# Sorting tokens by expert ahead of layer 0's feed-forward, in a four-layer gated cross-attention kernel

### Which function is being tuned?

```python
# layer 0, feed-forward: every token goes to one of 8 experts (top 1)
def _L0_ffn_ref(x, W1, b1, W2, b2, Wr, br):      # W1: 8 x 128 x 512, W2: 8 x 512 x 128
    routing_logits = (x @ Wr + br) / TEMPERATURE
    routing_probs = jax.nn.softmax(routing_logits, axis=-1)
    indices = jnp.argmax(routing_probs, axis=-1)
    out = jnp.zeros_like(x)
    for i in range(num_experts):
        mask = (indices == i).astype(x.dtype)[..., None]
        xi = x * mask
        h = jax.nn.relu(xi @ W1[i] + b1[i])
        out = out + (h @ W2[i] + b2[i])
    return out
...
# layers 1 and 2, attention (both of this form, with a mask, and biases on q, k, v)
attn = jax.nn.softmax(scores, axis=-1)
out = jnp.einsum('bhqk,bhkd->bhqd', attn, v)
...
x = x + jnp.tanh(g_ffn[0]) * _L0_ffn_ref(_layernorm(x, axis=-1), ...)
```

### What was edited?

Routing and the masked feed-forward of layer 0 are replaced by three blocks. `plan_sparse` computes the logits, picks each token's expert, counts the tokens of each expert, gives every token a slot in a list sorted by expert in which each expert starts on a multiple of 256, and turns the list into row numbers; meanwhile the normalised tokens are written to HBM, a row each. `experts_sparse` runs 23 tiles of 256 slots: for each tile GpSimd issues five indexed transfers (the expert's weights, 128 rows of 4,112 bytes; two times 128 token rows of 512 bytes; two times 128 result rows out), and both products are plain float32 matmuls. `collect_sparse` reads the result rows, transposes them and adds them to `x`. The weights are copied into rows in HBM during layer 0's attention (`load_sparse0`). In `attention_small`, `invert` and what follows it run two steps later, and two groups are left for the end where one was.

```diff
@@ -240,13 +240,12 @@
 def load_moe0(sp, k, d):
-    load_expert0(sp, k, d, 0, k.m0_in)
...
@@ -886,7 +885,7 @@
     def finished(b):
-        return b // 4 - 1 if b % 4 == 3 and b >= 7 else None
+        return b // 4 - 2 if b % 4 == 1 and b >= 9 else None
@@ -1064,6 +1063,7 @@
                     multiply_values(b - 1, (2, 3))
                 if finished(b) is not None:
                     multiply_out(finished(b))
+            multiply_out(NG - 2)
             multiply_out(NG - 1)
@@ -1126,8 +1126,9 @@
                     add_output(finished(b))
-            normalise(NG - 1)
-            add_output(NG - 1)
+            for g in (NG - 2, NG - 1):
+                normalise(g)
+                add_output(g)
@@ -1178,8 +1179,8 @@
                         exponentials(b, j)
-                if b % 4 == 2 and b >= 6:
-                    invert(b // 4 - 1)
+                if b % 4 == 0 and b >= 8:
+                    invert(b // 4 - 2)
                 for j in PAIRS[0]:
                     if 0 <= b < B:
                         exponentials(b, j)
@@ -1187,6 +1188,7 @@
                     copy_result(b - 1)
                 if finished(b) is not None:
                     copy_output(finished(b))
+            copy_output(NG - 2)
             invert(NG - 1)
             copy_output(NG - 1)
...
+TS = 256
+SH = TS // P
+def sparse_tiles(picks):
+    return (picks * T) // TS + E - 1
+def sparse_layout(k, nt):
+    at = 0
+    def carve(n):
+        nonlocal at
+        at += n
+        return k.work[:, at - n:at]
+    k.sp_token, k.sp_source, k.sp_expert = (carve(n).bitcast(I32) for n in (nt * SH, nt * SH, nt))
+    k.sp_relu_b, k.sp_base = carve(E * J), carve(1)
+    k.sp_w2 = carve(E * J * P)
+    return carve
+def plan_sparse(nc, k, name, nt, loads):
...
+    stage = [carve(GT) for _ in range(G)]
...
+        @block.scalar
+        def _(act):
+            act.wait_ge(k.m0_in, k.m0_n)
+            act.activation(k.sp_relu_b, k.b1_0[:, :], ACT.Relu).then_inc(rb_ready, 1)
+            for g in range(G):
+                act.wait_ge(turned, g + 1)
+                act.activation(stage[g], k.bank[2 + g % 4], ACT.Copy).then_inc(stored_copy, 1)
+        @block.tensor
+        def _(pe):
+            pe.wait_ge(k.m0_in, k.m0_n)
+            for b in range(B):
+                ins = pe.matmul(k.bank[0][:, b * E:(b + 1) * E], k.xn_t[:, b * P:(b + 1) * P], k.wr0[:, :], start=True, stop=True)
+            ins.then_inc(logits, 1)
+            pe.wait_ge(upper_ready, 2)
+            pe.matmul(k.bank[1][:, 0:P], k.mean[:, :], upper, start=True, stop=True).then_inc(iota_done, 1)
+            for g in range(G):
+                wait_past(pe, stored_copy, g - 3)
+                for i in range(TPG):
+                    at = g * GT + i * P
+                    ins = pe.transpose(k.bank[2 + g % 4][:, i * P:(i + 1) * P], k.xn_t[:, at:at + P], k.ident[:, :])
+                ins.then_inc(turned, 1)
+            pe.wait_ge(hot_ready, 1)
+            pe.matmul(k.bank[6][:, 0:B * E], upper, flat(hot), start=True, stop=True)
+            pe.matmul(k.bank[7][:, 0:B * E], k.mean[:, :], flat(hot), start=True, stop=True).then_inc(counted, 1)
+            for q in range(4):
+                pe.wait_ge(places_ready, q + 1)
+                for b in range(8 * q, 8 * q + 8):
+                    ins = pe.matmul(k.bank[1][:, 0:NH], low[:, b, :], high[:, b, :], start=b == 0, stop=b == B - 1)
+            ins.then_inc(tokens_done, 1)
...
+            def step(ins):
+                nonlocal n
+                n += 1
+                ins.then_inc(small, 1)
+                dve.wait_ge(small, n)
+            dve.wait_ge(iota_done, 1)
+            step(dve.tensor_scalar(iota, k.bank[1][:, 0:P], float(P), None, ALU.mult))
+            step(dve.tensor_reduce(part, upper, AX.X, ALU.add))
+            step(dve.tensor_scalar(part, part, -1.0, float(P - 1), ALU.mult, ALU.add))
+            dve.wait_ge(logits, 1)
+            step(dve.tensor_tensor(la, three(k.bank[0][:, 0:B * E]), each(k.br0[:, :], B), ALU.add))
+            step(dve.tensor_reduce(s1, la, AX.X, ALU.max))
+            step(dve.tensor_tensor(la, la, over(s1, E), ALU.is_equal))
+            step(dve.tensor_tensor(lb, la, each(k.iota[:, :], B), ALU.mult))
+            step(dve.tensor_reduce(s2, lb, AX.X, ALU.min))
+            dve.tensor_tensor(hot, each(k.iota[:, :], B), over(s2, E), ALU.is_equal).then_inc(hot_ready, 1)
+            step(dve.tensor_scalar(value, iota[:, 0:B], float(P), part, ALU.mult, ALU.add))
+            step(dve.tensor_scalar(value, value, 1.0, None, ALU.add))
+            dve.wait_ge(counted, 1)
+            step(dve.tensor_scalar(flat(tot), k.bank[7][:, 0:B * E], float(P), None, ALU.mult))
+            src, dst, d_ = tot, ca, 1
+            while d_ < B:
+                dve.tensor_copy(dst[:, 0:d_, :], src[:, 0:d_, :]).then_inc(small, 1)
+                n += 1
+                step(dve.tensor_tensor(dst[:, d_:, :], src[:, d_:, :], src[:, 0:B - d_, :], ALU.add))
...
+            step(dve.tensor_reduce(te, full, AX.X, ALU.add))
...
+            ends = a_
+            step(dve.tensor_tensor(base, ends, te, ALU.subtract))
+            step(dve.tensor_scalar(base, base, float(TS), None, ALU.mult))
+            step(dve.tensor_tensor(owner, each(ends, nt), over(iota[:, 0:nt], E), ALU.is_le))
+            step(dve.tensor_reduce(ex, owner, AX.X, ALU.add))
+            step(dve.tensor_scalar(ex, ex, float(E - 1), float(P), ALU.min, ALU.mult))
+            step(dve.tensor_scalar(ex, ex, part, None, ALU.add))
+            step(dve.tensor_copy(k.sp_expert, ex))
+            step(dve.tensor_tensor(pos, three(k.bank[6][:, 0:B * E]), cum, ALU.add))
+            step(dve.tensor_tensor(pos, pos, tot, ALU.subtract))
+            step(dve.tensor_tensor(pos, pos, each(base, B), ALU.add))
+            step(dve.tensor_tensor(pos, pos, hot, ALU.mult))
+            step(dve.tensor_reduce(slot, pos, AX.X, ALU.add))
+            step(dve.tensor_copy(si, slot))
+            step(dve.tensor_scalar(sj, si, 7, None, ALU.arith_shift_right))
+            step(dve.tensor_copy(hi, sj))
+            step(dve.tensor_scalar(lo, hi, -float(P), None, ALU.mult))
+            step(dve.tensor_tensor(lo, lo, slot, ALU.add))
+            step(dve.tensor_tensor(high, over(hi, NH), each(iota[:, 0:NH], B), ALU.is_equal))
+            step(dve.tensor_tensor(high, high, over(value, NH), ALU.mult))
+            for q in range(4):
+                some = slice(8 * q, 8 * q + 8)
+                dve.tensor_tensor(low[:, some, :], over(lo[:, some], P), each(iota, 8), ALU.is_equal).then_inc(places_ready, 1)
+            dve.wait_ge(tokens_done, 1)
+            step(dve.tensor_scalar(tok, k.bank[1][:, 0:NH], 1.0, None, ALU.subtract))
+            step(dve.tensor_scalar(none, tok, 0.0, None, ALU.is_lt))
+            step(dve.tensor_scalar(part, part, 1.0, None, ALU.add))
+            step(dve.tensor_scalar(spare, none, part, None, ALU.mult))
+            step(dve.tensor_tensor(spare, spare, tok, ALU.add))
+            step(dve.tensor_copy(k.sp_source, spare))
+            step(dve.tensor_scalar(spare, iota[:, 0:NH], float(P), part, ALU.mult, ALU.add))
+            step(dve.tensor_scalar(spare, spare, float(T), None, ALU.add))
+            step(dve.tensor_tensor(none, none, spare, ALU.mult))
+            step(dve.tensor_tensor(tok, tok, none, ALU.add))
+            step(dve.tensor_copy(k.sp_token, tok))
+def experts_sparse(nc, k, name, nt):
...
+    NW, NX = 3, 3
...
+        @block.gpsimd
+        def _(pool):
+            def fetch(t):
+                if t >= NW:
+                    pool.wait_ge(y_done, t - NW + 1)
+                    pool.wait_ge(bias_ready, 2 * (t - NW + 1))
+                pool.indirect_dma_start(wt[t % NW], None, k.sp_w_d[:, :],
+                                        bass.IndirectOffsetOnAxis(k.sp_expert[:, t:t + 1], 0)).then_inc(w_in[t % NW], 16)
+                if t >= NX:
+                    pool.wait_ge(tr_done, t - NX + 1)
+                for s in range(SH):
+                    at = t * SH + s
+                    pool.indirect_dma_start(xs[t % NX][:, s * P:(s + 1) * P], None, k.sp_x_d[:, :],
+                                            bass.IndirectOffsetOnAxis(k.sp_source[:, at:at + 1], 0)).then_inc(x_in[t % NX], 16)
+            def put(t):
+                pool.wait_ge(y_ready, t + 1)
+                for s in range(SH):
+                    at = t * SH + s
+                    pool.indirect_dma_start(k.sp_y_d[:, :], bass.IndirectOffsetOnAxis(k.sp_token[:, at:at + 1], 0),
+                                            ys[t % 2][:, s * P:(s + 1) * P], None).then_inc(y_out[t % 2], 16)
+            for t in range(nt):
+                fetch(t)
+                if t >= 2:
+                    put(t - 2)
+            put(nt - 2)
+            put(nt - 1)
+            for i in range(2):
...
+        @block.tensor
+        def _(pe):
+            def turn(t):
```

(248 more changed lines are left out.)

### What does the profiler show before the change?

One profiled execution on the slowest core, in us unless ns is written; L12 is line 12 of the kernel. 1 busy time (PEld: TensorE's weight loads), 2 busy tenths in 40 slices (PEclk: granted clock), 3 DMA queues, 4 the chain that ended last, 5 costly groups with the idle time before them and its releaser, 6 DMA issues. The chain is left out here.

```text
span 3803.3 us, 77715 instructions
## 1 busy us (share of the span) xinstructions
PE 3420.9 (90%) x26495; PEld 2687.8 (71%) x26590; DVE 2512.9 (66%) x4490; ACT 2483.6 (65%) x6381; POOL 514.4 (14%) x767
## 2 busy tenths in 40 slices
PE   7999988999876679779999989999899998889998
PEld 5888866777554345458888868888688886557776
DVE  4777758888454545367777757777566665567776
ACT  4777766888444424455555557777577776759997
POOL 2222210000111100100101012222122221001000
PEclk8999999999898689889999989999899999979999
DMA  3000000000222042100000000000000000000000
GB/s 87 1 0 0 0 1 17 12 11 1 72 67 54 16 112 57 47 17 9 17 8 9 0 7 0 0 0 0 1 1 0 0 0 0 1 12 12 17 6 22
DMA packets 92367, 65.92 MB, mean 17 GB/s; under 512 B 39896, under 2 KB 77472, under 8 KB 92192
## 3 DMA queue, kind: packets, MB, share of 16 engines
q1 hardware_dynamic: 92192, 63.59, 6.3%
HBM read 44.68 MB, written 18.89 MB: 17 GB/s over the span
## 5 line engine op out<-in xcount | busy, mean ns | idle before, releaser
L1651 DVE TENSOR_TENSOR f_h_lo<-f_h,f_h_hi 128x512 fp32r<-128x512 f32 x832 | 594.2, 717 | 173.3 <-ACT f_h_hi L1606 163.0
L1604 ACT ACTIVATE f_h<-score,b 128x512 f32<-128x512 f32 x544 | 377.8, 694 | 75.1 <-PE score L1507 50.3
L1606 ACT ACTIVATE f_h_hi<-score,b 128x512 fp32r<-128x512 f32 x544 | 375.9, 691 | 0.0
L1505 PE MATMUL score<-f_x_hi,f_w_hi 128*128 (+1 forms) x832 | 351.4, 422 | 15.3 <-DVE f_x_lo L1624 15.3
L1505 PE MATMUL bank<-f_h_hi,f_w_hi 128*128 128x512 f32 x832 | 326.6, 393 | 1.4 <-DVE f_h_lo L1651 1.0
L1507 PE MATMUL score<-f_x_lo,f_w_hi 128*128 (+1 forms) x832 | 327.1, 393 | 0.0
L1506 PE MATMUL score<-f_x_hi,f_w_lo 128*128 (+1 forms) x832 | 325.6, 391 | 0.0
L1507 PE MATMUL bank<-f_h_lo,f_w_hi 128*128 128x512 f32 x832 | 324.4, 390 | 0.0
L1506 PE MATMUL bank<-f_h_hi,f_w_lo 128*128 128x512 f32 x832 | 323.5, 389 | 0.0
L1596 ACT ACTIVATE f_silu<-score 128x512 f32<-128x512 f32 x256 | 153.2, 599 | 220.5 <-PE score L1507 220.3
L749 ACT ACTIVATE work_layer<-work_layer 128x128 f32<-128x128 f32 x512 | 199.1, 397 | 123.1 <-DVE work_layer L695 123.1
(11 more groups left out here) (337 smaller groups left out, 8461.6 us busy)
## 6 DMA issues: line engine op xcount, KB each, us to landing
qk_rows<-work_layers SPq DMA_DIRECT2D x16, 512.0 KB, 4.6
work_layers<-qk_rows SPq DMA_DIRECT2D x128, 64.0 KB
o_rows<-work_layers SPq DMA_DIRECT2D x128, 64.0 KB
work_layers<-o_rows SPq DMA_DIRECT2D x32, 256.0 KB, 3.0
raw_experts<-in_L_ffn_W SPq DMA_DIRECT2D x16, 256.0 KB, 3.0
raw_experts<-in_L_ffn_We SPq DMA_DIRECT2D x16, 256.0 KB, 2.9
work_layer<-in_x SPq DMA_DIRECT2D x8, 256.0 KB, 3.5
work_layer<-in_ctx SPq DMA_DIRECT2D x8, 256.0 KB, 3.7
```

Of the source, the lines that this page charges most:

```text
L1505: pe.matmul(bank, wh[:, at:at + P], hi, start=first, stop=False)
L1604: act.activation(slot(h, j % NH), HBANK[j], fn, bias=f.b1[:, at:at + 1]).then_inc(h_ready, 1)
L1606: act.activation(slot(hh, j), HBANK[j], fn, bias=f.b1[:, at:at + 1]).then_inc(hi_ready, 1)
L1651: dve.tensor_tensor(slot(hl, j), slot(h, j % NH), slot(hh, j).bitcast(F32), ALU.subtract).then_inc(lo_ready, 1)
```

### What were the times without the change?

| quantity | value |
|---|---|
| time, median of 3 runs | 3806.25 us (3804.93 to 3808.74) |
| the profiled execution's own time | 3804.99 us |
| its span in the profile | 3803.3 us |
| busy: PE, VectorE, ScalarE, GpSimd | 90%, 66%, 65%, 14% of the span |
| routing and layer 0's feed-forward | from 561.0 to 967.5 us of the span |
| small attentions of layers 1 and 2 | about 986 to 1230 us and 1322 to 1610 us |

### Faster or slower?

Run time went down by 2.6%.

The kernel takes 3707.2 us (median of 4 runs, 3705.35 to 3710.81) against 3806.78 us before (4 runs, 3804.93 to 3808.74): a ratio of 0.9739, 95% interval 0.9723 to 0.9756. The profiled execution's span is 3703.6 us, 99.7 us less than the 3803.3 us of before.

| stretch, from start to start | before | after | difference |
|---|---|---|---|
| up to the end of the normalisation ahead of the feed-forward | 559.0 | 556.7 | -2.3 |
| layer 0: routing and feed-forward, up to the next normalisation | 409.8 | 357.7 | -52.1 |
| layer 1: normalisations and attention | 284.4 | 248.5 | -35.9 |
| layer 1: int8 product | 47.5 | 47.6 | +0.1 |
| layer 2: normalisations and attention | 330.4 | 323.4 | -7.0 |

A forecast was written before the change was run, and what follows sets the result against it. GpSimd's ordered loop was taken to bound layer 0's new feed-forward: tiles 288 us, planning 50, filling 8, collecting 18, in sum 364, 42 less than before. With 25 us from the attentions, likeliest 3739 us, range 3640 to 3825.

The forecast's parts named there:

- That TensorE would cease to be the limit, and GpSimd's ordered loop take its place: Layer 0's feed-forward: TensorE needs 88 us for all tiles, so GpSimd's in-order loop bounds it, 23 turns, 288 us.
- The terms of a tile: Layer 0's tile loop: 6.0 + 3.0 + 0.5 + 2.1 us, up to 2 more at low clock, about 12.5.
- Planning and collecting: Layer 0, around the tiles: planning some 50 us, from logits, transposes and short VectorE steps; collecting 18 us.
- Replaced stretch in all: Layer 0's routing and feed-forward: 406.5 us go, 364 us come, 42 us less.
- The small attentions: Two small attentions: two steps later the sums are there, so ScalarE's 54.5 us wait shrinks; 25 us gained from both.
- The way to a slower kernel: Layer 0's tile loop: an indexed issue costs 2.2 us, not 1.2; turn 17.5 us, kernel 3854 us; chance of slower 0.15.

### Why was the prediction right, and which terms were off?

The main cause of the 99.6 us is two gains that add up. In layer 0's feed-forward, TensorE's dense work over all tokens (371 us busy of 379 us) gave way to 23 tiles of sorted tokens, which took 12.0 us each in a loop of waits between GpSimd and TensorE: 52 to 55 us less. In the two small attentions, ScalarE's wait for sums that are on their way through DMA fell from 54.5 to 6.4 us, and with it TensorE's wait behind ScalarE: 43 to 44 us less. With the sorted feed-forward alone the kernel took 3750.45 us, with the later inversion alone 3761.13 us, against 3804.93 us for the kernel before in the same comparison; together they took 3707.2 us against 3806.78 us.

The forecast of 3739 us was 67 us less than before. Both gains were put too low: 42 us for layer 0, where 53 came, and 25 us for the attentions, where 43 came.

- **That TensorE would cease to be the limit, and GpSimd's ordered loop take its place: right.** Dense work fell from 32,768 to 5,888 token rows (18%), TensorE's busy time in the tiles to 152 us, but the 406.5 us of routing and feed-forward fell only to 353 us (561 to 914 us of the span). GpSimd runs in order and waited 141.6 us in all for results that ScalarE could copy only when TensorE had done a product standing behind the very rows that GpSimd had fetched just before. With five buffers for weights and rows instead of three nothing changed (3708.79 us); with five buffers and the results sent one tile later the kernel took 3587.79 us, a tile 6.5 us. With five buffers, the place of the results among the five issues held back 121 us.
- **The terms of a tile: a near sum, in part by luck.** The forecast was 12.5 us: five issues at 1.2 us, 3.0 us of landing, 0.5 for the copy, 2.1 for transposes and second product, about 1 for a low clock. In a tile read from the timeline the five issues took 6.1 us (0.95 to 0.99 us each with 0.30 us between them), 1.5 us passed from the end of the last issue until its rows had landed, transposes and second product took 4.1 us (755.49 to 759.59 us, at a granted clock of 0.50, the 1.2 GHz level), and the copy with the gaps around it 0.7 us. The landing was put 1.5 us too high, the products with the clock 1.1 us too low, and these two errors hid each other. The mean tile took 12.0 us.
- **Planning and collecting: right.** 50 and 18 us were forecast, 49 and 18 us were measured. Of planning, 30.9 us are TensorE at a clock of 0.57; VectorE's own instructions are 22.9 us.
- **Replaced stretch in all:** 42 us less were forecast and 53.5 us came. 10 of the 11 us between them are the tiles: 286 us, with the filling of the loop, where 288 + 8 were forecast.
- **The small attentions: the mechanism right, the size off.** The term that was mis-sized is this: ScalarE waits 54.5 us for the sums, TensorE waited for ScalarE 25.7 us in the first attention, and "I expect 25 us from both". The kernel with this part alone gained 43.8 us. In the traces of before and of the whole change the gain is 42.9 us: 32.1 us of TensorE's idle time (24.6 in layer 1, 7.5 in layer 2) and 10.8 us of its busy time. The idle time came out 7 us above the forecast's 25 us, and the busy time was a term left out. In layer 1's stretch the same 3,374 recorded instructions took 216.5 us before and 205.2 us after, while the granted clock in the middle of the attention rose from 0.91 (over 140 us, with the waits in it) to 1.00 (over 100 us, without them); in layer 2, where it was 1.00 before and after, they took no less. With the sorted feed-forward alone, where the waits stayed, the instructions of this stretch took 216.6 us; with the later inversion alone, 204.5 us. So 30 us less of ScalarE's wait there (33.6 to 3.5 us) made the stretch 35.9 us shorter. In layer 2's attention 18 us less of the same wait (20.9 to 2.9 us) were worth only 7.0 us: there TensorE had waited for ScalarE only 8.1 us in all, and was already busy 146 of 160 us at a clock of 1.00.
- **The way to a slower kernel** was an indexed issue of 2.2 us. It took 1.29 us with its gap, and so did not come about.

The Trainium skill, in "DMA: Bandwidth & Descriptors", section "Anatomy of one DMA — SWDGE (gpsimd) path", says that DMA engines do not wait on semaphores and that the wait happens on the issuing sequencer. This case's traces agree: GpSimd stood 6.4 us per tile ahead of the sending of results, and the fetches behind it stood with it. With five buffers these fetches had nothing of their own left to wait for, and GpSimd still stood 140.9 us in all. The same section fits one transfer as 2.0 us plus its bytes over 436,000 per us, an estimate of 3.2 us for a tile's weights (128 x 4,112 bytes) and 2.15 us for 128 rows of 512 bytes; the trace has 4.1 and 2.8 us from issue to landing, and the measurement decides.

### What carries over to other kernels?

When an engine that runs in order issues both the fetches and the stores of a pipeline, place each store so far behind that its data are ready before the engine comes to it, and give the fetches enough buffers to run ahead of it. Here more buffers alone gave nothing (3708.79 us with five), and five buffers with the store one tile later gave 3587.79 us. A cut in dense work to 18% is worth only what the next loop allows, so write down that loop, issue by issue, before the arithmetic. A wait in the middle of a stage can be worth more than its length where TensorE's clock is below full (35.9 us for 30), and much less where TensorE hardly waits for the engine that waits (7.0 us for 18).

### What did the runs show of the hardware?

- An indexed transfer costs GpSimd the same for 128 rows of 4,112 bytes (0.986 us median) as for 128 rows of 512 bytes (0.947 us), with 0.30 us ahead of each; from issue to landing the first takes 4.1 us and the second 2.8 us.
- The same 16 recorded instructions of a tile's second product took 3.33 us behind a pause of 2.45 us and 1.96 us in the next tile, behind one of 0.99 us, in the timeline of the kernel with five buffers and the results sent later (below). The granted clock, from the start of the transposes to the end of the product, was 0.54 in the first, nearly all of it at the 1.2 GHz level, and in the product of the second 1.00, the 2.4 GHz level. The mean over the tiles was 0.84 there, with TensorE busy 120.7 of 170 us; with five buffers alone it was 0.71, with TensorE busy 148.7 of 286 us.

```profile
695.25 3.33 PE L1971 MATMUL bank<-work_layers 128*128 128x128 f32 x16
...
701.57 1.96 PE L1971 MATMUL bank<-work_layers 128*128 128x128 f32 x16
```

```profile
694.77:698.40 3.63, 3.63 (x18) 3.63 (x19) 0.00 (x0) 0.38 (x1) 2.93 (x3) 0.54 0.28 83
...
701.57:703.53 1.96, 1.96 (x19) 1.96 (x18) 0.00 (x0) 0.38 (x1) 1.63 (x2) 1.00 0.15 48
```
